# fp32 scores in the windowed attention, and smaller reorderings around the first attention

**Trace summary.** One profiled execution on the slowest core, in us unless ns is written; L12 is line 12 of the kernel. 1 busy time (PEld: TensorE's weight loads), 2 busy tenths in 40 slices (PEclk: granted clock), 3 DMA queues, 4 the chain that ended last, 5 costly groups with the idle time before them and its releaser, 6 DMA issues. The chain is left out here.

```text
span 310.3 us, 6413 instructions; the slowest of 8 cores (306.5 to 310.3 us)
## 1 busy us (share of the span) xinstructions
PE 285.5 (92%) x2355; PEld 136.2 (44%) x2355; DVE 244.0 (79%) x422; ACT 217.6 (70%) x374; POOL 106.4 (34%) x155
## 2 busy tenths in 40 slices
PE   5999999999999989999999989699768998899992
PEld 2424223222332323322232223447556676889982
DVE  0447899999999989999999803468999754999874
ACT  2476688888888878888888797103667843888750
POOL 2600000000030253312405400025568511799972
PEclk9999999999999999999999999989999999999997
DMA  5074204333341000000000000019200000091000
GB/s 137 4 267 141 87 27 146 100 99 103 95 130 26 1 6 2 0 3 1 3 2 0 3 2 3 0 37 289 81 0 2 0 4 0 0 262 46 1 4 17
DMA packets 19404, 16.51 MB, mean 53 GB/s; under 512 B 3064, under 2 KB 17288, under 8 KB 19272
## 3 DMA queue, kind: packets, MB, share of 16 engines
q1 hardware_dynamic: 18268, 15.63, 17.2%
q10 hardware_dynamic: 1104, 0.46, 0.6%
HBM read 12.74 MB, written 3.28 MB: 52 GB/s over the span
## 5 line engine op out<-in xcount | busy, mean ns | idle before, releaser
L402 ACT ACTIVATE e_ring<-ps 128x1024 f32<-128x1024 f32 x128 | 130.0, 1025 | 23.7 <-PE ps L669 19.7
L507 DVE TENSOR_REDUCE neg_parts<-ps 128x2 f32<-128x1024 f32 x114 | 135.1, 1219 | 5.7 <-PE ps L651 3.4
L689 PE MATMUL ps<-e_ring,v_stage 128*32 128x256 f32 x1024 | 81.4, 391 | 0.0
L669 PE MATMUL ps<-q_stack,k_stack 50*128 50x512 bf16 x256 | 49.7, 386 | 1.1 <-DMA q_stack<-shiftT 1.1
L651 PE MATMUL ps<-k_stack,q_stack 48*128 48x512 bf16 x256 | 49.6, 383 | 1.0 <-DVE m_top L498 0.3
L259 POOL CAST shift<-neg_top 128x8 bf16<-128x8 f32 x16 | 3.0, 190 | 114.4 <-DVE neg_top L473 88.2
L669 PEld LDWEIGHTS ps<-q_stack,k_stack 50*128 50x128 bf16 x256 | 12.2, 92 | 53.0 <-issue 28.6
L689 PEld LDWEIGHTS ps<-e_ring,v_stage 128*32 128x32 f32 x1024 | 20.3, 108 | 30.4 <-issue 28.8
L1442 POOL TENSOR_TENSOR act_lo<-act,act_hi 128x256 fp32r<-128x256 f32 x30 | 23.4, 804 | 2.2 <-ACT act_hi L1471 2.2
L651 PEld LDWEIGHTS ps<-k_stack,q_stack 48*128 48x128 bf16 x256 | 12.5, 93 | 24.4 <-ACT e_ring L402 13.0
L603 PE MATMUL ps<-warm 128*128 128x512 bf16 x65 | 20.4, 433 | 1.2 <-DVE warm L420 1.2
(11 more groups left out here) (235 smaller groups left out, 484.5 us busy)
## 6 DMA issues: line engine op xcount, KB each, us to landing
qk_rows<-parts SPq DMA_DIRECT2D x24, 128.0 KB, 1.9
w_raw<-in_L_ffn_W_up SPq DMA_DIRECT2D x6, 512.0 KB, 6.4
w_raw<-in_L_ffn_W_down SPq DMA_DIRECT2D x6, 256.0 KB, 6.3
k_stack<-qk_rows SPq DMA_DIRECT2D x14, 96.0 KB
q_stack<-qk_rows SPq DMA_DIRECT2D x14, 96.0 KB
parts<-in_L_ffn_W_up SPq DMA_DIRECT2D x4, 256.0 KB, 3.5
w_qkv<-in_L_ffn_qkv_w SPq DMA_DIRECT2D x3, 256.0 KB, 4.0
expert_sel<-in_expert_sel SPq DMA_DIRECT2D x1, 768.0 KB, 7.2
```

The lines of the kernel that those rows point to most:

```text
L402: nc.scalar.activation(e_ring[:, i % E_RING], slot(S_ITEM[i]), ACT.Exp).then_inc(z["e_done"], 1)
L507: v.tensor_reduce(neg_parts[:].rearrange("p r t c a -> p (r t c) a")[:, at, :], slot(M_ITEM[b]), AX.X, ALU.max, negate=True).then_inc(z["m ...
L669: m = mm(slot(item)[:, a, :], k_stack[rows, pair, kt * P:(kt + 1) * P], q_stack[rows, pair, 512 * qc:512 * qc + 512], start=True, stop=True)
L689: m = mm(ps[row:row + 32, bank, at:at + 256].rearrange("p (t q) -> p t q", t=2), v_stage[:, kt, 2 * V_ORDER.index(pair) + a, :], e, start= ...
```

**Old kernel.**

| what | before |
|---|---|
| time, median of 3 runs | 312.17 us (311.70 to 312.46) |
| the profiled execution | 312.13 us; span of its slowest core 310.3 us |
| spans of the 8 cores | 306.5 to 310.3 us |
| first attention's steady part, 35 to 180 us | PE busy 143.1 us, DVE 137.0 us, ACT 122.2 us of 145 |
| its end, 194 to 206 us | PE busy 9.5 us of 12, granted clock 0.86 |
| second attention, 217 to 245 us | DVE busy 25.4 us, PE 22.5 us, POOL 19.5 us, ACT 19.4 us of 28 |
| experts, 256 to 310 us | PE busy 45.8 us, DVE 42.0 us, POOL 37.7 us, ACT 34.9 us of 54 |

**Task.**

```python
# first attention: 16 heads of 8, 1024 keys, no mask, scores scaled per head by lam
scores = einsum('bihd,bjhd->bhij', q, k) * scale * lam
out = einsum('bhij,bjhd->bihd', softmax(scores), v)
normed = (out - mean(out over i, d)) * rsqrt(var + EPS) * gn_w + gn_b   # per head
x = layernorm(x + normed @ Wo + bo)
# second attention: 16 query heads of 64, 4 key heads, window 128, a sink per head
h = rmsnorm(x, attn_norm_w)
q, k, v = split(h @ qkv_w + qkv_b); q, k = rope(q), rope(k)
logits = einsum('bhqd,bhkd->bhqk', q, repeat(k, 4)) / sqrt(64)   # causal, 128 keys back
attn = exp(logits - logaddexp(logsumexp(logits), sink))
x = x + (attn @ v) @ proj_w + proj_b
# experts: 32 experts, top 4, silu(g) * u @ W_down, weighted sum; then layernorm
```

**Patch.** In the second attention queries and keys are no longer split. The transposed queries and keys are kept in fp32, four heads go through two transposes rather than four, and each group has four fp32 products over 64 rows rather than eight fp32r products over 128. In the head of the first attention the relu is taken bank by bank, and one copy is moved behind the first relu. In its last unit the value products run two steps behind the scores, one value product stays behind the transposes of the first half rather than three, and 10 matmuls of zeros are added (3, 4 and 3).

```diff
-                nc.scalar.activation(m_over[:, n % 2], slot(2 * n), ACT.Relu).then_inc(z["m_over"], 1)
+                for a in range(2):
+                    nc.scalar.activation(m_over[:, n % 2, a, :], slot(2 * n)[:, a, :], ACT.Relu).then_inc(z["m_over"], 1)
...
             for n in range(HELPED):
                 exceed(n)
+                if n == 0:
+                    stack_copy(3)
...
-                v.wait_ge(z["m_over"], n + 1)
                 v.wait_ge(z["m_ready"], 2 * n + 2)
                 for a in range(2):
+                    v.wait_ge(z["m_over"], 2 * n + a + 1)
...
+                if i > LAST_UNIT:
+                    values(i - V_LAG + 1)
+                elif i == LAST_UNIT:
+                    values(i - V_LAG)
+                    values(i - V_LAG + 1)
+                elif i >= V_LAG:
                     values(i - V_LAG)
...
-            pe.wait_ge(z["e_done"], STEPS - 2)
+            values(STEPS - 2)
             pe.wait_ge(z["o_all"], 6)
             pe.wait_ge(z["o_last"], 3)
             turn_half(0)
-            for i in range(STEPS - V_LAG, STEPS):
-                values(i)
+            values(STEPS - 1)
+            keep_warm(3, 1)
             o_turn(3, 0)
             o_turn(3, 1)
+            keep_warm(4, 1)
             pe.wait_ge(z["o_last"], 6)
             turn_half(1)
...
-            keep_warm(GN_WARM)
+            keep_warm(GN_WARM + 3)
...
-DVE_STEPS = """r0 r1 r2 f0 k0 k1 q0 q1 r3 m0 r4 m1 q2 r5 q3 m2 k2 m3 q4 r6 p0 q5 m4 q6 p1 m5 q7 p2 m6 p3 m7 p4 d6 d7 p5 p6 p7 x0 x1""".split()
+DVE_STEPS = """r0 r1 r2 f0 r3 m0 r4 m1 r5 m2 m3 r6 p0 m4 p1 m5 p2 m6 p3 m7 p4 d6 d7 p5 p6 p7 x0 x1""".split()
...
-        q_rot = sb("q_rot", [P, GROUPS, REP, 2, FDH])
+        q_rot = sb("q_rot", [P, GROUPS, 2, 2, FDH])
...
-                nc.scalar.copy(q_hi[:, g % 3].rearrange("p a n -> p (a n)"), ps[:, QT_BANK[g], :]).then_inc(z["qT_hi"], 1)
+                nc.scalar.copy(qT[:, g % 3].rearrange("p a n -> p (a n)"), ps[:, QT_BANK[g], 0:2 * P]).then_inc(z["qT_hi"], 1)
...
-            def q_low(g):
-                v.wait_ge(z["qT_hi"], g + 1)
-                hi = q_hi[:, g % 3].rearrange("p a n -> p (a n)")
-                v.tensor_tensor(q_lo[:, g % 3].rearrange("p a n -> p (a n)"), ps[:, QT_BANK[g], :], hi, ALU.subtract).then_inc(z["qT_lo"], 1)
-
-            def k_low(n):
-                v.wait_ge(z["kT_hi"], n + 1)
-                low = kT[FDH:P, :, n * P:n * P + P]
-                v.tensor_tensor(low, ps[FDH:P, KT_BANK[n], :].rearrange("p (a n) -> p a n", a=KV), low, ALU.subtract).then_inc(z["kT_lo"], 1)
...
-                    mm(o, ident16[:], mask[:, t, :], start=True, stop=False)
-                    for j in range(2):
-                        r = 2 * n + j
-                        mm(o[:, 256 * j:256 * j + 256], q_hi[:, g % 3, r, :], keys, start=False, stop=False)
-                        m = mm(o[:, 256 * j:256 * j + 256], q_lo[:, g % 3, r, :], keys, start=False, stop=(j == 1))
+                    for b in range(2):
+                        rows = slice(FDH * b, FDH * b + FDH)
+                        m = mm(ps[:, 2 * (g % 2) + b, 256 * n:256 * n + 256], qT[rows, g % 3, n, :], kT[rows, k, t * P:t * P + 2 * P],
+                               start=False, stop=(n == 1))
```

More of the change, by code:

```diff
@@ L46 @@
 V_LAG = 3
+LAST_UNIT = STEPS - TILES
 V_SLOT = [p % 3 if p < 6 else 0 for p in range(PAIRS)]
@@ L174, in slot_free @@
             if before < 2 * HELPED and before % 2 == 0:
-                pe.wait_ge(z["m_over"], before // 2 + 1)
+                pe.wait_ge(z["m_over"], before + 2)
             elif before < 2 * HELPED:
@@ L344, in _ @@
             stack_copy(2)
-            stack_copy(3)
             def stage_values(m):
@@ L759, in _ @@
                     maxima(i + M_AHEAD)
-                if i >= STEPS - M_AHEAD:
+                if i >= STEPS - M_AHEAD and i != LAST_UNIT:
                     scores(i)
-                if i >= V_LAG:
+                if i > LAST_UNIT:
[4 more added lines that the diff above has]
+                elif i >= V_LAG:
                     values(i - V_LAG)
@@ L765, in _ @@
                     keep_warm(STEP_WARM, O_BANK + 1)
-                if i < STEPS - M_AHEAD:
+                if i < STEPS - M_AHEAD or i == LAST_UNIT:
                     scores(i)
@@ L911, in window_attention @@
         rot_b = sb("rot_b", [P, ROTS, 512])
-        q_rot = sb("q_rot", [P, GROUPS, REP, 2, FDH])
+        q_rot = sb("q_rot", [P, GROUPS, 2, 2, FDH])
         k_rot = sb("k_rot", [P, NEAR, KV, 2, FDH])
-        q_hi = sb("q_hi", [P, 3, REP, P], F32R)
-        q_lo = sb("q_lo", [P, 3, REP, P], F32R)
-        kT = sb("kT", [P, KV, NEAR * P], F32R)
+        qT = sb("qT", [P, 3, 2, P])
+        kT = sb("kT", [P, KV, NEAR * P])
         v_win = sb("v_win", [P, NEAR, KV * FDH])
@@ L948, in window_attention @@
         TURN_BANK = [(1, 3) if g == GROUPS - 2 else P_BANK for g in range(GROUPS)]
-        names = ("hT_ps hT_hi hT_lo item_ps rope rope_read rot rot_first v_sb qT_ps qT_hi qT_lo kT_ps kT_hi kT_lo s_ps negmax bias exp sink_in sink_e "
+        names = ("hT_ps hT_hi hT_lo item_ps rope rope_read rot rot_first v_sb qT_ps qT_hi kT_ps kT_hi s_ps negmax bias exp sink_in sink_e "
                  "den inv weights weights_dve pT_ps0 pT_ps1 pT_sb0 pT_sb1 pv yT_sb proj_ps x1 x2 squares").split()
@@ L967, in rotated @@
             at = 0 if kind == "k" else REP * (i % 2)
-            dst = k_rot[:, i] if kind == "k" else q_rot[:, i]
+            if kind == "q":
+                parts = [r[:, item % ROTS, at * FDH:(at + REP) * FDH].rearrange("p (b m d) -> p b m d", m=2, d=FDH) for r in (rot_a, rot_b)]
+                return eng.tensor_tensor(q_rot[:, i].rearrange("p m b d -> p b m d"), parts[0], parts[1], ALU.add)
+            dst = k_rot[:, i]
             both = [r[:, item % ROTS, at * FDH:(at + REP) * FDH].rearrange("p (h d) -> p h d", d=FDH).unsqueeze(2).broadcast_to([P, REP, 2, FDH])
@@ L1121, in first_queries @@
                 rotated(v, "q", i).then_inc(z["rot_first"], 1)
-            steps = {"r": rope, "f": first_queries, "k": k_low, "q": q_low, "m": maxima, "d": share_out, "p": p_copy, "x": residual}
+            steps = {"r": rope, "f": first_queries, "m": maxima, "d": share_out, "p": p_copy, "x": residual}
             for step in DVE_STEPS:
@@ L1136, in project_in @@
                 if i == 6:
-                    pe.wait_ge(z["kT_lo"], NEAR)
+                    pe.wait_ge(z["kT_hi"], NEAR)
                 mm(o, bias_sel[:], bias_of(bias_rows, "L0_ffn_qkv_b", at.start, 512), start=True, stop=False)
@@ L1152, in q_turn @@
                 if g > 1:
-                    pe.wait_ge(z["qT_lo"], g)
-                for n in range(REP):
-                    m = tr(ps[:, QT_BANK[g], n * P:(n + 1) * P], q_rot[:, g, n].rearrange("p a d -> p (a d)"), ident[:])
+                    pe.wait_ge(z["qT_hi"], g)
+                for n in range(2):
+                    m = tr(ps[:, QT_BANK[g], n * P:(n + 1) * P], q_rot[:, g, n].rearrange("p b d -> p (b d)"), ident[:])
                 m.then_inc(z["qT_ps"], 1)
@@ L1171, in scores @@
                 else:
-                    pe.wait_ge(z["kT_lo"], 2)
+                    pe.wait_ge(z["kT_hi"], 2)
                     pe.wait_ge(z["v_sb"], 2)
                 if g == KV:
-                    pe.wait_ge(z["kT_lo"], NEAR)
+                    pe.wait_ge(z["kT_hi"], NEAR)
                     pe.wait_ge(z["v_sb"], NEAR)
-                pe.wait_ge(z["qT_lo"], g + 1)
-                keys = kT[:, k, t * P:t * P + 2 * P]
+                pe.wait_ge(z["qT_hi"], g + 1)
+                for b in range(2):
+                    mm(ps[:, 2 * (g % 2) + b, :], ident16[:], mask[:, t, :], start=True, stop=False)
                 for n in range(2):
-                    o = ps[:, 2 * (g % 2) + n, :]
-                    mm(o, ident16[:], mask[:, t, :], start=True, stop=False)
-                    for j in range(2):
-                        r = 2 * n + j
-                        mm(o[:, 256 * j:256 * j + 256], q_hi[:, g % 3, r, :], keys, start=False, stop=False)
-                        m = mm(o[:, 256 * j:256 * j + 256], q_lo[:, g % 3, r, :], keys, start=False, stop=(j == 1))
+                    for b in range(2):
+                        rows = slice(FDH * b, FDH * b + FDH)
+                        m = mm(ps[:, 2 * (g % 2) + b, 256 * n:256 * n + 256], qT[rows, g % 3, n, :], kT[rows, k, t * P:t * P + 2 * P],
+                               start=False, stop=(n == 1))
                 m.then_inc(z["s_ps"], 1)
@@ L1214, in weighted_sums @@
                 elif w == 0:
-                    pe.wait_ge(z["qT_lo"], GROUPS)
+                    pe.wait_ge(z["qT_hi"], GROUPS)
                 pe.wait_ge(z[f"pT_sb{w}"], 2 * j + 2)
```

**Effect.** Run time went down by 2.4%.

| | before | after |
|---|---|---|
| median of 4 runs | 312.26 us (311.70 to 312.46) | 304.75 us (304.33 to 305.25) |
| ratio | | 0.9763, 95% interval 0.9743 to 0.9783 |
| span of the slowest core in the profiled run | 310.3 us | 303.0 us |
| spans of all cores | 306.5 to 310.3 us | 299.9 to 303.0 us |

What follows compares the result with a forecast made beforehand. It took a chain around the engines, none full, to bound the second attention. Terms 6.0 + 1.0 + 0.3 + 0.2 = 7.5 us, cut to 7.0 us for ScalarE's exponentials taking over, gave 305.2 us, range 302.3 to 308.8 us.

Steps and rivals of the forecast that it cites:

- VectorE's subtractions for the low parts stand in the chain: Second attention: removing VectorE's subtractions ends TensorE's waits of 3.4 and 1.9 us and about 0.7 us at the start; 6.0 us.
- fp32 scores cost TensorE nothing because the row halves overlap: Second attention: a group's four fp32 products take two times 0.50 us, against some 1.0 us for eight fp32r products.
- The prediction's rival: Second attention: row halves do not overlap, 2.0 us per group, no gain, 313.5 us; slower by over 0.3% given 0.05.
- The last value products: End of first attention: one value product instead of three behind the last exponential, 1.0 us off the chain into GroupNorm.
- The zero matmuls: Ahead of the second attention: added zero matmuls may keep the granted clock up; up to 1.1 us, 0.3 us counted.
- The head: Head of first attention: VectorE's first shared reduction starts earlier, but TensorE is nearly full there; 0.2 us.
- its largest term: Second attention: the 6.0 us from VectorE's subtractions and TensorE's waits for them.
- the others: The remaining terms: 1.0 us for last value products, 0.3 us for zero matmuls, 0.2 us for the first attention's head.

**Why the prediction was right, and which of its terms were not.**

Predicted were 305.2 us, between 302.3 and 308.8 us, from a sum of 7.5 us of which 7.0 us were counted. Measured were 304.75 us. **The main cause is the second attention, 5.05 us shorter on every core** (55.8 to 50.75 us from its start to the first gate of the experts). With it alone the kernel took 306.49 us, against 312.01 us beside it. Two things make up the stage's gain: VectorE's subtractions are gone (2.7 to 3.5 us), and GpSimd's query rotations are half as large (1.7 to 2.5 us). The larger of two figures is what each costs while the other stands.

- **That VectorE's subtractions for the low parts stand in the chain: right, but not the whole of it, and mis-sized.** The prediction gave them 6.0 us: TensorE's waits of 3.4 and 1.9 us, and 0.7 us at the start of the stage. With them put back alone, at 686 ns each and with TensorE waiting for them, the stage took 53.4 us instead of 50.7 us, so they are worth 2.7 us. With the rotations at full size as well they are worth 55.9 - 52.4 = 3.5 us. The start alone, up to the first maximum, gave 0.9 us (10.6 to 9.7 us). The mis-sized step is to count the whole of a wait as the price of the instruction that ended it: waits of 4.2 us stood against 2.7 us, and waits of 5.0 us against 3.5 us.
- **The query rotations were not in the sum at all.** The new layout also halves them, from 1342 to 753 ns on GpSimd. With them at their old size, and nothing else put back, the stage took 52.4 us on four cores and 53.7 us on four, and the kernel 307.20 us. With subtractions and rotations both back it took 55.9 to 56.3 us and the kernel 309.81 us, while the changed first attention with the old second one took 309.76 us. In the kernel before, the rotations' share was hidden: TensorE's query transposes waited 0.4 us for them and 3.4 us for the subtractions, which came last. That 6.0 us were predicted for a stage that gave 5.05 us is in part luck, as 1.7 to 2.5 us of it came from a cause that the prediction did not have.
- **How the rotations cost time is shown in part.** Directly, TensorE waited 2.7 us for the full rotations on core 1, and its transposes did not wait for the halved ones (only their weight loads did, 1.1 us against 3.7 us). On four of the eight cores the longest of these waits, 2.0 us, was followed by a fall of the granted clock (mean 0.76 over 7 us, against 1.00 on the others). The four fp32 score products right behind it took 2.08 us instead of 1.14 us, and these cores lost 1.3 us more. GpSimd also holds up VectorE, as the kernel after shows, where its divisions and rotations stand beside VectorE's four-column additions (timeline: start, length):

```profile
220.51 1.89 POOL L969 TENSOR_TENSOR probs<-probs,inv 128x1024 f32<-128x1024 f32 x1
220.73 1.68 DVE L1071 TENSOR_TENSOR den<-sink_e,sums 128x4 f32<-128x4 f32 x1
...
228.92 0.73 POOL L978 TENSOR_TENSOR q_rot<-rot_a,rot_b 128x256 f32<-128x256 f32 x1
229.11 0.55 DVE L1099 TENSOR_TENSOR sink_in<-bias,sink 128x4 f32<-128x4 f32 x1
```

  220.51 + 1.89 = 222.40 and 220.73 + 1.68 = 222.41; 228.92 + 0.73 = 229.65 and 229.11 + 0.55 = 229.66. VectorE's addition ends when GpSimd's instruction ends, though it has only four columns. The Trainium skill (SBUF — State Buffer, SBUF: two separate sides) says that a VectorE instruction with two SBUF inputs and a GpSimd instruction that reads SBUF exclude each other for the whole instruction; the trace agrees, with 1.68 us for four columns. Summed over the stage on core 1, such additions took 2.8 us more than 0.16 us each in the kernel after and 5.4 us more with the full rotations. But it is not shown that this lengthens the stage: the excess was 4.2 us in the kernel before and only 1.3 us with the subtractions back alone, where the stage was 2.7 us longer than after. How much of the stage's 1.7 us on core 1 belongs to this and how much to TensorE's waits was not tried apart.
- **That fp32 scores cost TensorE nothing because the row halves overlap: nearly right.** The four products took 1.07 us where two times 0.50 us was predicted, and a group 1.60 us instead of 1.39 us. The prediction's rival, in which the halves do not overlap, a group's products take 2.0 us and the time ends at 313.5 us, did not come.
- **The last value products: the term was 1.0 us, measured 0.4 us.** The time from the last exponential to the raw copy fell from 2.6 to 2.2 us. The transposes of the first half (191.09 us) now stand between the last exponential and the last value product, and VectorE's statistics of that half ahead of the raw copy; in the kernel before, the transposes ran during the last exponential (from 191.42 us, value products from 191.99 us) and the statistics during the value products. So 0.6 us came back. Against that, the stretch from the first to the last exponential shortened by 0.5 us, which was not predicted; only the order in the last unit changed there.
- **The zero matmuls: 0.3 us counted, up to 1.2 us on a core.** In the kernel before, the granted clock of core 1 was at the lower level (0.50) from 201.0 to 204.4 us, the 13 ahead of the second attention took 4.13 us, and two of eight cores, one of them the slowest, lost 1.2 us there. After, none did, and the 13 took 2.97 us. With the ten added matmuls alone taken out the kernel took 305.58 us, 0.8 us more, but the intervals overlap; two of its cores lost 1.1 and 1.6 us. In all, 4 of 24 cores without them and 0 of 40 with them had the loss. That points to them, without proving it or the size.
- **The head: 0.2 us counted, 0.7 us gained and given back.** VectorE's full maxima start 0.7 us sooner after the first product on all cores. Then the first exponential comes 0.9 to 1.9 us behind them instead of 0.7 to 0.8 us, as TensorE waits for the load of the shift rows (0.99 us on core 1). From first product to first exponential the mean over the cores is 16.1 us before and after: nothing is left. Why that load lands later was not tried.

With the first attention's changes alone the kernel took 309.76 us, 2.25 us less than before, where the prediction had 1.0 + 0.3 + 0.2 = 1.5 us. In the traces of the kernels before and after, core 1, the slowest in both, gains 1.2 us of clock, 0.5 us between the first and the last exponential and 0.4 us behind the last, and loses 0.5 us in the head. That the sum of 7.5 us is also the measured gain is luck: its largest term was 1.0 us too high, and the others were 0.75 us too low together.

**What to carry to other kernels.**

A wait in the profile names the last releaser only, and here it was longer than what the releaser's removal brought (4.2 us against 2.7 us): put the work back alone, as an experiment, before giving it the whole gain. Where two causes may stand in one chain, put back each alone and both together. When a layout change also shrinks work on an engine that looks idle (GpSimd at 34% of the span here), count it: here TensorE waited for GpSimd's instructions, and short ones of VectorE with both inputs in SBUF were held up by them. A short wait can also cost more than its length: on four cores the clock fell behind one. And a stage that gets ready earlier only gains if the next load does too.

**What the runs showed of the hardware.**

- Four-column additions of VectorE with both inputs in SBUF took 0.14 to 0.16 us at the least and up to 1.72 us while GpSimd worked, ending within 0.01 us of GpSimd's instruction in the two pairs shown.
- Two fp32 products over 64 rows each, in different banks, ran side by side: 0.134 us per record of 256 columns, against 0.0625 us with four side by side.
- TensorE's granted clock fell on some cores of a run and not on others with the same program. Without the added zero matmuls it was 0.51 from 194.9 to 198.3 us on core 1, after a stretch in which TensorE had waited 0.81 and 0.74 us for VectorE between short transposes: five zero matmuls took 2.34 us and, 3 us later, 1.24 us.
- With the rotations at full size TensorE waited 1.97 or 1.98 us for one of them on all eight cores. Behind it the clock fell to the lower level on four (0.50 from 228.1 to 231.5 us on core 0), and their second attention took 53.7 us instead of 52.4 us.
